# Adapter rows stored instead of the first sum, the first ten transposes on TensorE, key units along diagonals

**Profiler page.** The page is one execution under the profiler, slowest core; times in us unless marked ns, Lnnn a source line. Parts: engine busy times, 40 slices in busy tenths (PEclk is TensorE's granted clock), DMA queues, the critical chain, the costliest instruction groups (busy, mean ns, idle before and its releaser), DMA issues.

```text
span 1804.9 us, 29356 instructions; the slowest of 8 cores (1746.9 to 1804.9 us)
## 1 busy us (share of the span) xinstructions
PE 1381.2 (77%) x8168; PEld 708.3 (39%) x8316; DVE 926.0 (51%) x1968; ACT 641.5 (36%) x1351; POOL 401.6 (22%) x789
## 2 busy tenths in 40 slices
PE   0147797998789899598899999737687877777882
PEld 0023343443334344244455455423344434444441
DVE  1534433643554561144567778613465666666663
ACT  1333421111111112334455556523353543444531
POOL 0000121111212211211113434431111222332321
PEclk9978899899889999799999999958899899999996
DMA  9899974898998867757999999997999998999982
GB/s 218 246 266 259 246 163 149 160 178 170 165 176 193 195 173 236 256 103 150 174 182 196 182 193 204 187 227 168 170 177 194 177 187 170 177 201 167 173 181 90
DMA packets 554294, 337.49 MB, mean 187 GB/s; under 512 B 489232, under 2 KB 499472, under 8 KB 546448
## 3 DMA queue, kind: packets, MB, share of 16 engines
q1 hardware_dynamic: 495184, 181.63, 56.0%
q0 software_dynamic: 44160, 124.52, 25.8%
q10 hardware_dynamic: 14784, 29.36, 5.4%
HBM read 154.75 MB, written 83.89 MB: 132 GB/s over the span
## 4 chain that ended last, share of the span: by engine, by line
DMA 36%; SPq 20%; PE 17%; DVE 12%; issue 9%; ACT 5%; POOL 1%; ACTq 1%; DVEq 0%; POOLq 0%
DMA work<-work 20%; SPq L1473 19%; PE ps_all L378 8%; DMA xu<-x_ext 6%; DMA u_s<-xu 4%; DMA xu<-wq 3%; PE ps_all L580 3%; DVE stat L657 3%; DVE nm L839 3%; ACT work L1092 2%; DMA tab<-u_s 2%; PE ps_all L459 2%; PE ps_all L328 2%; PE ps_all L496 1%; DVE work L674 1%
## 5 line engine op out<-in xcount | busy, mean ns | idle before, releaser
L378 PE MATMUL ps_all<-w,work 128*128 128x512 bf16 x2251 | 523.0, 390 | 23.8 <-ACT w L997 21.0
L1092 ACT ACTIVATE work<-ps_all,nm 128x1024 bf16<-128x1024 f32 (+7 forms) x288 | 273.6, 951 | 429.9 <-DVE nm L839 247.9
L839 DVE TENSOR_REDUCE nm<-ps_all 128x1 f32<-128x1024 f32 (+7 forms) x288 | 292.4, 1016 | 126.8 <-PE ps_all L512 109.1
L378 PEld LDWEIGHTS ps_all<-w,work 128*128 128x128 bf16 x2304 | 228.6, 100 | 302.4 <-issue 49.4
L580 PE MATMUL ps_all<-w,work 128*128 128x512 bf16 x1104 | 281.5, 394 | 11.3 <-DMA work<-work 4.9
L459 PE MATMUL ps_all<-w,work 128*128 128x512 bf16 x1109 | 265.6, 383 | 20.8 <-DVE w L819 18.6
L657 DVE BATCH_NORM_STATS2 stat<-xu 128x6 f32<-128x512 f32 x216 | 138.9, 685 | 122.5 <-DMA xu<-x_ext 111.5
L496 PE MATMUL ps_all<-w,work 128*128 128x512 bf16 (+3 forms) x520 | 143.5, 356 | 35.2 <-ACT work L1092 34.7
L535 PE MATMUL ps_all<-w,work 128*128 128x128 bf16 x1856 | 139.5, 224 | 26.4 <-DMA work<-work 13.1
L459 PEld LDWEIGHTS ps_all<-w,work 128*128 128x128 bf16 x1152 | 107.5, 98 | 132.6 <-issue 23.0
L580 PEld LDWEIGHTS ps_all<-w,work 128*128 128x128 bf16 x1152 | 110.9, 101 | 122.9 <-issue 25.1
(11 more groups left out here) (72 smaller groups left out, 1300.8 us busy)
## 6 DMA issues: line engine op xcount, KB each, us to landing
xu<-x_ext SPq DMA_DIRECT2D x18, 1024.0 KB, 6.4
u_s<-xu POOLq DMA_DIRECT2D x18, 1024.0 KB, 6.6
tab<-u_s SPq DMA_DIRECT2D x72, 256.0 KB, 4.7
y<-work POOLq DMA_DIRECT2D x72, 256.0 KB, 4.8
w<-wk ACTq DMA_DIRECT2D x16, 1024.0 KB, 11.6
xu<-wq SPq DMA_DIRECT2D x16, 1024.0 KB, 6.7
w<-wv ACTq DMA_DIRECT2D x12, 1024.0 KB, 9.9
unT_s<-work POOLq DMA_DIRECT2D x18, 512.0 KB, 3.5
```

The costliest lines, as they stand in the source:

```text
L378: i = e.matmul(K.bank(r % 6), K.unT[t % G][:, c * 128:(c + 1) * 128], K.w(w, qd, c), start=(c == 0), stop=(c == NCH - 1))
L839: e.reduce_max(K.nm[:, n % 4:n % 4 + 1], reg[:, 0:128 * len(kv)], axis=AX, negate=True).then_inc(S.a_max, 1)
L1092: e.activation(K.p[n % 3][:, 0:w], K.ps[:, (n % 2) * 1024:(n % 2) * 1024 + w], AF.Exp, bias=K.nm[:, n % 4:n % 4 + 1], accum_out=K.sums[:, ...
```

**Timings so far.**

| | us |
|---|---|
| time, median of 3 (range) | 1818.63 (1814.41 to 1821.79) |
| the profiled execution's own time | 1806.53 |
| its span on the slowest core, core 6 | 1804.9 |
| spans of even cores / odd cores | 1777.6 to 1804.9 / 1746.9 to 1767.7 |
| busy: TensorE matmul, VectorE, ScalarE, GpSimd | 1381.2, 926.0, 641.5, 401.6 |
| mean granted clock, core 6 | 0.925 |
| u_s stores: 18 of 1024 KB, issue to landing | 6.6 each |
| x loads: 18 of 1024 KB, issue to landing | 6.4 each |

**Reference program.**

```python
# x (4, 4096, 2048) f32; 16 heads of 128, window 1024; 8 adapters of rank 16, top 2
def ffn(x):                                # gated adapters
    w, sel = top_k(softmax(x @ gate_w.T), 2)
    combine = scatter(sel, w / w.sum(-1))  # (T, 8)
    h = einsum('td,erd->ter', x, lora_A)
    return einsum('ter,te,eor->to', h, combine, lora_B) * 2.0
def attn(x):
    q, k, v = heads(x @ wq), heads(x @ wk), heads(x @ wv)
    q, k = rotary(q), rotary(k)
    a = softmax(where(in_window, q @ k.T * 128**-0.5, min))
    return merge(a @ v) @ wo
x = x + 0.5 * ffn(layernorm(x))            # "the first sum"
x = x + attn(layernorm(x))
x = x + 0.5 * ffn(layernorm(x))
```

**Modification.** The first sum is no longer stored. The inner rows chT of each own tile (128x128, bf16) are stored in its place; phase B2 loads x again from its input, loads chT, and puts chT times bs_sb into the accumulation of the output projection with one more matmul a quarter. The buffer xu is reloaded as soon as the second normalization has read it. The transposes of the first five tiles, two each, are done on TensorE with the identity and evicted by ScalarE. The 20 key units of those tiles run along diagonals (tile plus quarter constant), and all 20 value units after them. The four quarters of the adapters' product are spread between key units, and each quarter's statistics follow its sum. The rotary tables are loaded after the first chT. The core of the diff:

```diff
+KFIRST = sorted(((t, q) for t in range(G) for q in range(4)), key=lambda u: (u[0] + u[1], u[0]))
+def stage_units(d):
+    return [u for u in KFIRST if u[0] + u[1] == d]
...
+def tx(f):
+    return 2 * f - 1 if f else 0
+def tu(f):
+    return 2 * f + 2 if f < G - 1 else 2 * G - 1
...
+def pe_t(e, K, n, src, ln):
+    S = K.S
+    e.wait_ge(S.ln_ap, ln)
+    for q in range(4):
+        if 4 * n + q >= 2:
+            e.wait_ge(S.x_ev, 4 * n + q - 1)
+        for c in range(4):
+            i = e.matmul(K.bank(6 + q % 2, c * 128, c * 128 + 128),
+                         src[:, (4 * q + c) * 128:(4 * q + c + 1) * 128], K.id_sb[:],
+                         start=True, stop=True)
+        i.then_inc(S.x_mm, 1)
...
 def pe_phase_a(e, K, R):
...
+    for d in range(G):
+        f, u = d + 1, stage_units(d)
+        if f < G:
+            pe_tx(e, K, f)
+        pe_tu(e, K, R, d)
+        if f < G:
+            pe_gate_a(e, K, f)
+        pe_k(e, K, R, u[0][0], u[0][1])
+        if f < G:
+            pe_c(e, K, f, 6)
+        if d >= 1:
+            pe_k(e, K, R, u[1][0], u[1][1])
+        if f < G:
+            pe_ya(e, K, f, 0)
+            pe_ya(e, K, f, 1)
+        if d >= 2:
+            pe_k(e, K, R, u[2][0], u[2][1])
+        if f < G:
+            pe_ya(e, K, f, 2)
+            pe_ya(e, K, f, 3)
+        if d >= 3:
+            pe_k(e, K, R, u[3][0], u[3][1])
...
@@ def pe_o
         m = e.matmul(K.bank(5 + g % 2), K.oT[i % 2][:, c * 128:(c + 1) * 128],
-                     K.w(K.w1, qd, c), start=(c == 0), stop=(c == NCH - 1))
+                     K.w(K.w1, qd, c), start=(c == 0), stop=False)
     if c1 == NCH:
-        m.then_inc(S.o_mm, 1)
+        if qd == 0:
+            e.wait_ge(K.ld_c[i % 2], 16 * (i // 2 + 1))
+        e.matmul(K.bank(5 + g % 2), K.cu[i % 2], K.bs_sb[:, qd * 512:(qd + 1) * 512],
+                 start=False, stop=True).then_inc(S.o_mm, 1)
...
+def dve_y(e, K, R, f, s):
+    S = K.S
+    e.wait_ge(S.y_mm, 4 * f + s + 1)
+    x = K.xu[f % 2][:, s * 512:(s + 1) * 512]
+    e.tensor_add(x, x, K.bank(7 - s % 2)).then_inc(S.y_add, 1)
+    e.wait_ge(S.y_add, 4 * f + s + 1)
+    dve_bn(e, K, ln2(R, f) - 1, K.xu[f % 2], s)
...
+def act_t(e, K, n, out):
+    S = K.S
+    for q in range(4):
+        e.wait_ge(S.x_mm, 4 * n + q + 1)
+        e.activation(out[:, q * 512:(q + 1) * 512], K.bank(6 + q % 2), AF.Copy).then_inc(S.x_ev, 1)
...
@@ def act_phase_a
+    for d in range(G):
+        f, u, j = d + 1, stage_units(d), 4 * d + 4
+        if f < G:
+            act_tx(e, K, f)
+        act_t(e, K, tu(d), K.unT[d])
+        if f < G:
+            act_ge(e, K, f)
+        act_k(e, K, R, u[0][0], u[0][1])
+        if f < G:
+            act_c(e, K, R, f, 6)
+            act_rstd(e, K, ln1(f + 1) - 1)
+        act_cast(e, K, j, j + 1)
+        if d >= 1:
+            act_k(e, K, R, u[1][0], u[1][1])
+        act_cast(e, K, j + 1, j + 2)
...
-def pool_st_u(e, K, R, f):
+def pool_st_c(e, K, R, f):
     if f >= R.OFF:
-        e.wait_ge(K.S.y_add, 4 * f + 4)
-        e.dma_start(out=K.us[f - R.OFF], in_=K.xu[f % 2][:]).then_inc(K.st_u[f % 2], 16)
+        e.wait_ge(K.S.c_ev, f + 1)
+        e.dma_start(out=K.cTd[f - R.OFF], in_=K.chT[:]).then_inc(K.S.st_c, 16)
...
+def sp_x(e, K, R, f):
+    if f + 2 < R.NT:
+        e.wait_ge(K.S.ln_ap, ln2(R, f))
+        e.dma_start(out=K.xu[f % 2][:], in_=K.xd[f + 2]).then_inc(K.ld_x[f % 2], 16)
...
@@ def sp_u
-    e.dma_start(out=K.uq[g % 2], in_=K.us[i][:, s * 512:(s + 1) * 512]).then_inc(K.ld_u[g % 2], 16)
+    e.dma_start(out=K.uq[g % 2], 
+                in_=K.xd[R.OFF + i][:, s * 512:(s + 1) * 512]).then_inc(K.ld_u[g % 2], 16)
```

More of the change, by code:

```diff
@@ L88 @@
     "cast_qa", "cast_qd", "cast_o", "ld_wo0", "ld_wo1", "ld_wo2", "ld_wo3",
-    "ld_un0", "ld_un1", "ld_u0", "ld_u1", "ld_qs0", "ld_qs1", "ld_os0", "ld_os1",
+    "ld_un0", "ld_un1", "ld_u0", "ld_u1", "ld_c0", "ld_c1", "ld_qs0", "ld_qs1", "ld_os0", "ld_os1",
     "ld_k0", "ld_k1", "ld_k2", "ld_k3", "ld_v0", "ld_v1", "ld_v2", "ld_v3",
     "st_k0", "st_k1", "st_k2", "st_v0", "st_v1", "st_v2", "st_v3",
-    "st_u0", "st_u1", "st_un0", "st_un1", "st_un2", "st_un3", "st_un4",
+    "st_c", "st_un0", "st_un1", "st_un2", "st_un3", "st_un4",
     "st_q0", "st_q1", "st_o0", "st_o1", "st_y0", "st_y1",
-    "t_xn", "t_un", "t_k0", "t_k1", "t_k2", "t_q0", "t_q1", "t_q2", "t_q3",
+    "x_mm", "x_ev", "t_xn", "t_un", "t_k0", "t_k1", "t_k2", "t_q0", "t_q1", "t_q2", "t_q3",
     "t_p0", "t_p1", "t_p2", "t_x3",
@@ L134, in __init__ @@
         self.vs = dt("v_s", [MAXT, 128, D], BF16, "Internal")
-        self.us = dt("u_s", [MAXQ, 128, D], F32, "Internal")
+        self.cTd = dt("cT_s", [MAXQ, 128, ER], BF16, "Internal")
         self.unTs = dt("unT_s", [MAXQ, 128, D], BF16, "Internal")
@@ L150, in __init__ @@
         self.s2_sb = tab[:, MAXT * 64:2 * MAXT * 64]
+        self.cu = [tab[:, 2048 + 128 * j:2176 + 128 * j] for j in range(2)]
         self.uq = [tab[:, 1024 * j:1024 * j + 1024].bitcast(F32) for j in range(2)]
@@ L217, in __init__ @@
         self.st_v = (S.st_v0, S.st_v1, S.st_v2, S.st_v3)
-        self.st_u = (S.st_u0, S.st_u1)
+        self.ld_c = (S.ld_c0, S.ld_c1)
         self.st_un = (S.st_un0, S.st_un1, S.st_un2, S.st_un3, S.st_un4)
@@ L257, in last, with k_order @@
         e.wait_ge(self.sem, self.n)
+KFIRST = sorted(((t, q) for t in range(G) for q in range(4)), key=lambda u: (u[0] + u[1], u[0]))
+def k_order(t, qd):
+    return KFIRST.index((t, qd)) if t < G else 4 * t + qd
 def k_unit(R, t, qd):
     if t < G:
-        return (4 * t if t < 2 else 5 * t) + qd
+        return k_order(t, qd)
     if t < R.NT - 4:
@@ L267, in k_unit @@
     return 8 * (R.NT - 4) + 4 * (t - (R.NT - 4)) + qd
+def stage_units(d):
+    return [u for u in KFIRST if u[0] + u[1] == d]
 def v_unit(R, t, qd):
     if t < G:
-        return 5 * G + (qd - 1) * G + t if qd else (5 * t + 4 if t else 8)
+        return 4 * G + qd * G + t
     if t < R.NT - 4:
@@ L348, in pe_gate_a, with pe_tx, pe_tu, pe_ya @@
     e.wait_ge(S.ld_ga, 16)
-    e.wait_ge(S.t_xn, 16 * (f + 1))
+    if f < G:
+        e.wait_ge(S.x_ev, 4 * tx(f) + 4)
+    else:
+        e.wait_ge(S.t_xn, 16 * (f - G + 1))
     if f >= 1:
         e.wait_ge(S.y_add, 4 * f)
+    if 1 <= f < G:
+        e.wait_ge(S.x_ev, 4 * tu(f - 1) + 4)
+    if f == G:
+        e.wait_ge(S.x_ev, 4 * tu(G - 1) + 4)
     pe_gate(e, K, f, 6, K.xnT)
-def pe_y01_a(e, K, f):
+def pe_t(e, K, n, src, ln):
     S = K.S
[L357 to L363, removed]
-    S = K.S
[L365 to L368, removed]
+    e.wait_ge(S.ln_ap, ln)
[7 more added lines that the diff above has]
+        i.then_inc(S.x_mm, 1)
+def pe_tx(e, K, f):
+    if f >= 1:
+        e.wait_ge(K.S.y_add, 4 * f)
+    pe_t(e, K, tx(f), K.xn[0], ln1(f))
+def pe_tu(e, K, R, f):
+    e.wait_ge(K.S.y_add, 4 * f + 4)
+    pe_t(e, K, tu(f), K.xn[1], ln2(R, f))
+def pe_ya(e, K, f, s):
+    S = K.S
+    if s == 0:
+        e.wait_ge(S.ld_bs, 16)
+        e.wait_ge(S.c_ev, f + 1)
+    if s >= 2:
+        e.wait_ge(S.y_add, 4 * f + s - 1)
+    pe_y(e, K, s, 7 - s % 2)
 def pe_unit(e, K, r, t, qd, w):
     S = K.S
-    e.wait_ge(S.t_un, 16 * (t + 1))
+    if t < G:
+        e.wait_ge(S.x_ev, 4 * tu(t) + 4)
+    else:
+        e.wait_ge(S.t_un, 16 * (t - G + 1))
     if r >= 6:
@@ L394, in pe_v @@
     pe_unit(e, K, v_unit(R, t, qd), t, qd, K.w2)
[L397 to L410, removed]
-def pe_phase_a(e, K, R):
[L414 to L423, removed]
-            pe_v(e, K, R, t, 0)
[L425 to L438, removed]
+def pe_phase_a(e, K, R):
+    S = K.S
+    e.wait_ge(S.ld_cst, 80)
+    pe_tx(e, K, 0)
+    pe_gate_a(e, K, 0)
+    pe_c(e, K, 0, 6)
+    for s in range(4):
+        pe_ya(e, K, 0, s)
+    for d in range(G):
[20 more added lines that the diff above has]
+            pe_k(e, K, R, u[3][0], u[3][1])
+    for d in range(G, G + 3):
+        for t, qd in stage_units(d):
+            pe_k(e, K, R, t, qd)
+    for qd in range(4):
+        f = G + qd // 2
+        for t in range(G):
+            if qd % 2 == 0 and t == 0:
+                pe_gate_a(e, K, f)
+            if qd % 2 == 0 and t == 1:
+                pe_c(e, K, f, 6)
+            if qd % 2 == 0 and t >= 2:
+                pe_ya(e, K, f, t - 2)
+            pe_v(e, K, R, t, qd)
+            if qd % 2 == 0 and t == 4:
+                pe_ya(e, K, f, 3)
+    for t in range(G, R.NT):
+        f = t + 2
+        if f < R.NT:
+            pe_gate_a(e, K, f)
+        pe_k(e, K, R, t, 0)
+        if f < R.NT:
+            pe_c(e, K, f, 6)
+        for qd in range(1, 4):
+            pe_k(e, K, R, t, qd)
+            if f < R.NT:
+                pe_ya(e, K, f, qd - 1)
+        if t < R.NT - 4:
+            pe_v(e, K, R, t, 0)
+        if f < R.NT:
+            pe_ya(e, K, f, 3)
@@ L439, in pe_phase_a @@
         if t < R.NT - 4:
-            for qd in range(4):
+            for qd in range(1, 4):
                 pe_v(e, K, R, t, qd)
@@ L664, in dve_aggr, with dve_apply @@
```

(280 more changed lines are left out.)

4 lines of the change are left out of this document (removed).

**Outcome.** Run time went down by 4.2%.

The changed kernel takes 0.9578 of the time of the kernel before, 95% interval 0.9538 to 0.9619; of 1818.3 us that is about 1742 us, 77 us less. The undisturbed executions took 1736.85, 1741.39 and 1746.45 us; two others, 1841.88 and 1857.65 us, ran with one die at a lower granted clock and are left out of the ratio. The profiled execution took 1736.85 us, with a span of 1735.3 us on core 6 (1804.9 before).

What follows compares the result with a forecast made beforehand. The opening was taken as bound by TensorE waiting for DMA, its later stages by weights and vector chain alike, the loop by store then load. Sum: 1818.6 - 50 - 25 + 8, about 1750 us, range 1712 to 1785.

Steps and rivals of the forecast that it cites:

- the opening: Stage of the first five tiles, where TensorE waits for DMA: its end moves from 300.11 us to near 250, 50 us won.
- the loop: Tile loop to the last key unit: without the store the next tile's load starts 6.93 us earlier, 25 us won.
- the second half: 72 added matmuls of about 0.22 us, 16 us of TensorE, of which about 8 us should show as loss.
- The case against it: ScalarE waits for late weights before evictions, the opening's gain is lost, 16 us show in full: 1835 us; slower given 0.04.
- a stage at 24 us: Opening, each stage after the first front: about 24 us, set by 4 MB of weights and the vector chain alike.
- ScalarE's order: ScalarE evicts transposes and casts weights in one order; waiting for late weights before evictions would give the opening's gain back.

**Why the time was right and two terms of its sum were not.**

The cause of the gain is the swap: the 1 MB store of the first sum is gone, and the load of the next x into the same buffer no longer waits for it. The kernel before with this swap alone took 0.961 of its time, interval 0.9545 to 0.9674; the changed kernel with the store and its wait put back took 0.998 (0.9932 to 1.0028); the changed kernel itself took 0.9578 (0.9538 to 0.9619). The rest of the change, alone, is not to be told from nothing.

The prediction said 1750 us, from 50 us won in the opening, 25 in the loop and 8 lost in the second half; the measured ratio gives 1742 us. The sum came out by luck: one term was 28 us too large and another 23 us too small. The case against it, 1835 us, was added up wrongly: 1818.6 us with nothing won in the opening and 16 us lost is 1835 only if the 25 us of the loop are dropped too, for which no reason was given; with them it is 1810.

**The opening: predicted 50 us, measured 22.** The eighth gate, which ends the stage of the first five tiles, moved from 302.9 to 280.6 us (means of the even cores). This is the step that failed, in three places.
- The prediction let the win come from the first tiles' transposes and the stores leaving the DMA queue together. With the swap of the store alone, and transposes on DMA as before, the eighth gate came at 285.8 us, 17 us earlier than before. The rest of the change without the swap brought 14 us at this gate (289.0 us), 11 us at the first query matmul, and nothing in the time (0.998). So the two overlap, and together they brought 22 us. These differences are rough, since the kernel before was traced in another set of runs, in which it was 23 us slower. Nor is a lead at this gate seen in the time: the changed kernel with its weight pieces cut, in the same set as the swap alone, passed it 11 us earlier (274.4 us) and took 1724.96 us in its one execution, where the swap alone took 1719.38 to 1725.67 us.
- It put a stage at 24 us, set "by 4 MB of weights and by the vector chain alike". Stages took 29.4 us. With the weight pieces cut to an eighth they stayed at 29.3 us, so the weights do not set them. What is left is the chain through VectorE and ScalarE; by its timeline, 4.35 us of a stage are two weight casts that ScalarE runs, without waiting for their data, in front of the evictions of the next transposes, but no run moved them. The prediction had named ScalarE's order as a danger, but through late weights.
- It did not count what the early gates leave undone. At the fifth gate the changed kernel was 28.7 us ahead of the swap alone (134.7 against 163.4), at the eighth 5. Of the 23.5 us between, about 14 are work not yet done: along the diagonals 6 units are finished at the fifth gate, in the old order 10, and a unit is 3.5 us. About 6 us are late value weights, since with the pieces cut the eighth gate came at 274.4 us. The remaining few were not traced.

**The loop: predicted 25 us, measured 48.** From the eighth gate to the first query matmul the even cores took 457.9 us before and 409.7 us after; 411.6 us with the swap alone. The mechanism was the right one, the term was sized too small: the prediction read the idle time of one window (21.5 us of 140) and counted little more than that for the whole loop, which is over three times as long; from 300 to 600 us alone TensorE was busy for 263.11 us before and 290.84 us after. And it counted the wait only. With as many bytes written from another buffer, so that no load of x waits for the store, the loop still took 436.4 us, 27 more than the changed kernel; with the store of the sum and its wait put back it took 461.2 us. These are not two shares of one sum, for the bytes act in different places. In the first of these kernels the median DMA transpose of the loop landed after 7.0 us in place of 4.5; SyncE, which issues transposes and loads of x in one order, stood 51.7 us in place of 34.6 before key buffers that were still being stored, and VectorE waited 30.6 us in place of 11.7 for an x that was asked for late (core 6, 300 to 600 us). In the second the transposes landed after 3.4 us, and it was the load of x, right behind the store, that took 10.6 us in place of 7.2. How the loss of the kernel before divides into wait and bytes stays open. The Trainium skill says in "DMA: Bandwidth & Descriptors", section "Issuing engines are not separate DMA queues", that transfers issued from different engines run on the same 16 DMA engines and interleave; the first of these kernels, where more stores issued by GpSimd went with slower transposes issued by SyncE, agrees with it.

In the first part of the changed loop nothing of this is left to win: tiles come 29.57 us apart on core 6 from 314.81 to 462.66 us, and eight units of 3.45 us with a gate and the small products make up that time.

**The second half: predicted 8 us more, not resolved.** From the first query matmul to the end the even cores took 1032.4 us before, 1037.4 us in the changed kernel, and 1019.2 us, in the other set of runs, with the swap alone, which has the same 72 further matmuls. Cores of one execution of the kernel before differ by 21 us in this stretch, and the four kernels of the other set, all with these matmuls, took from 1019.2 to 1028.9 us, so a cost of 8 us, or even of 16, can hide in it. The changed kernel without these matmuls was not measured. Nor did the changed kernel itself and the swap alone run in one set; the intervals of their ratios overlap, and which is faster stays open.

**What to carry to other kernels.**

When a buffer is stored and then reloaded, the store's time is in the chain of the next tile, though neither engine shows it as work: look at who waits for the load, and ask whether something small (here 32 KB of inner rows in place of 1 MB) lets the sum be formed again where it is needed. A gap that comes back in every tile is counted over the whole loop. The Trainium skill, "Perfetto Trace Analysis", section "Optimization Strategy", says that such a consistent bubble can mean that there are too few buffers; here the two buffers sufficed once one was released sooner, which the swap alone shows: TensorE's 35.4 us of waiting from 300 to 600 us on core 6 were gone. And bytes are counted besides the wait: the same bytes, from a buffer for which no load waits, still made the next load late, because an engine that issues in order stood before another buffer. And a lead at an early mark of a reordered stage is no gain until the same work is done on both sides: compare marks at which it is.
